# First stage of a two-layer graph kernel: Gram in two passes, parts of the norms from fp32 words, means on GpSimd

**Profile.** The page is one execution under the profiler, slowest core; times in us unless marked ns, Lnnn a source line. Parts: engine busy times, 40 slices in busy tenths (PEclk is TensorE's granted clock), DMA queues, the critical chain, the costliest instruction groups (busy, mean ns, idle before and its releaser), DMA issues.

```text
span 1068.5 us, 19143 instructions
## 1 busy us (share of the span) xinstructions
PE 960.4 (90%) x6772; PEld 538.5 (50%) x6772; DVE 782.4 (73%) x1701; ACT 604.8 (57%) x1047; POOL 235.1 (22%) x239
## 2 busy tenths in 40 slices
PE   3799899455779999999999999999999999999994
PEld 1355456332435555555555555555555555555552
DVE  6878856999854667767786776777777687777666
ACT  6677675998245455545555555554555555555421
POOL 2455555001311211211121121112112111111100
PEclk9999999867689999999999999999999999999997
DMA  7333630000011111322222232223223222322202
GB/s 255 107 116 119 238 118 1 1 1 0 1 39 31 21 21 51 79 69 61 65 68 76 60 85 65 61 65 82 63 65 84 60 63 64 83 65 53 82 1 79
DMA packets 98834, 72.62 MB, mean 68 GB/s; under 512 B 71988, under 2 KB 72116, under 8 KB 98740
## 3 DMA queue, kind: packets, MB, share of 16 engines
q1 hardware_dynamic: 98740, 71.39, 23.4%
HBM read 37.81 MB, written 16.78 MB: 51 GB/s over the span
## 4 chain that ended last, share of the span: by engine, by line
PE 66%; DVE 3%; issue 1%; ACT 0%; DMA 0%; POOL 0%; DVEq 0%
PE bank L1280 22%; PE bank L1281 21%; PE bank L1282 21%; PE bank L1464 3%; DVE arena L1134 1%; DVE xr L1253 0%; ACT arena L748 0%; DMA arena<-arena 0%; DVE arena L1143 0%; DVE arena L1161 0%; DVE arena L1228 0%; DVE arena L1216 0%; DVE xr L1140 0%; DVE arena L1229 0%; DVE arena L1213 0%
## 5 line engine op out<-in xcount | busy, mean ns | idle before, releaser
L422 POOL TENSOR_TENSOR arena<-arena 128x512 f16<-128x512 f32 x64 | 84.4, 1319 | 539.1 <-ACT arena L567 458.1
L1280 PE MATMUL bank<-arena 128*128 128x128 f16 (+2 forms) x832 | 195.2, 258 | 7.7 <-DVE arena L1134 5.1
L1281 PE MATMUL bank<-arena 128*128 128x128 f16 (+2 forms) x832 | 194.9, 258 | 0.0
L1282 PE MATMUL bank<-arena 128*128 128x128 f16 (+2 forms) x832 | 190.8, 258 | 0.0
L1134 DVE SCALAR_TENSOR_TENSOR arena<-bank,arena 128x512 f16<-128x512 f32 x128 | 88.0, 688 | 75.6 <-ACT arena L748 75.6
L748 ACT ACTIVATE arena<-bank 128x512 f16<-128x512 f32 x128 | 76.3, 596 | 109.9 <-PE bank L1282 109.7
L1280 PEld LDWEIGHTS bank<-arena 128*128 128x128 f16 x832 | 81.7, 98 | 54.3 <-issue 14.9
L1281 PEld LDWEIGHTS bank<-arena 128*128 128x128 f16 x832 | 81.8, 98 | 36.1 <-issue 1.1
L1280 PE MATMUL bank<-an_hi,arena 128*128 128x512 f16 x244 | 93.6, 384 | 6.4 <-issue 4.0
L1280 PE MATMUL bank<-wvo_hi,arena 128*128 128x512 f16 x256 | 97.5, 381 | 0.2 <-DMA arena<-arena 0.2
L1281 PE MATMUL bank<-wvo_lo,arena 128*128 128x512 f16 x256 | 97.4, 380 | 0.0
(11 more groups left out here) (254 smaller groups left out, 2183.7 us busy)
## 6 DMA issues: line engine op xcount, KB each, us to landing
xr<-in_x SPq DMA_DIRECT2D x19, 1024.0 KB, 5.4
out_x<-xr SPq DMA_DIRECT2D x64, 256.0 KB, 3.1
xr<-in_x SPq DMA_DIRECT2D x48, 256.0 KB, 3.1
arena<-arena SPq DMA_TRANSPOSE x128, 2.5
xr<-in_x SPq DMA_DIRECT2D x2, 512.0 KB, 4.2
raw<-in_L_gnn_W_lang SPq DMA_DIRECT2D x1, 1024.0 KB, 7.7
raw<-in_L_gnn_W_grav SPq DMA_DIRECT2D x1, 1024.0 KB, 10.2
raw<-in_L_gnn_W_V SPq DMA_DIRECT2D x1, 1024.0 KB, 13.1
```

The costliest lines, as they stand in the source:

```text
L422: gp.tensor_tensor(h_lo[j % 2], hf[j % 2], h_hi[j % 2], ALU.subtract).then_inc(hlo_ok, 1)
L1280: mm(out_, lh, rh, start=start, stop=False, **kw)
L1281: mm(out_, lh, rl_, start=False, stop=False, **kw)
L1282: return mm(out_, ll, rh, start=False, stop=stop, **kw)
```

**Old kernel.**

- time, median of 3: 1068.06 us
- profiled execution: its own time, its span: 1070.46 us, 1068.5 us
- TensorE busy: 960.4 us (90%)
- VectorE busy: 782.4 us (73%)
- ScalarE busy: 604.8 us (57%)
- GpSimd busy: 235.1 us (22%)
- mean granted clock of TensorE: 0.958 of full
- the last tiles of the first stage: around 180 us

**Computes.**

```python
h = jnp.maximum(_layernorm(x, axis=-1), 0.0)          # over the 512 nodes
xn = jnp.transpose(h, (2, 0, 1))                      # 512 x 64 x 128
x_norm = xn / jnp.maximum(jnp.linalg.norm(xn, axis=-1, keepdims=True), 1e-12)
mean_sim = jnp.einsum('nbl,mbl->nm', x_norm, x_norm) / B
_, idx = jax.lax.top_k(mean_sim, k + 1)               # k = 153; self removed, k kept
...
An = dinv[:, None] * A * dinv[None, :]                # A: mean_sim where kept
x = x + einsum('sd,sbl->dbl', An, einsum('nbl,lo->nbo', xn, adj)) + bias
# second layer on layernorm(x): two kernels of attention kind, V and O weights
```

**Change tried.**

- The Gram takes hi·hi for the upper blocks, hi·lo for the blocks above the diagonal, and hi·lo for the diagonal and the blocks below it into spare columns of the same banks and bank 7. At the end these cross blocks are copied to SBUF and added to the upper blocks with fp32 products against the identity (the diagonal also straight).
- A tile is normalised 12 entries behind instead of 13; high and low halves come two slots later, and the Gram 4 behind the broadcast instead of 3. The buffers go from 4 to 5 and 6.
- The bf16 parts of the norms are the high halves of fp32 words, read in place; the selector `pick` has 4 blocks (one for each 128 columns), so a broadcast is four matmuls, and it is built ahead of the first statistics.
- The product -mean/std moves from VectorE to GpSimd, for 4 tiles at a time.

```diff
-LAG = 13
-GRAM_LAG = 3
+LAG = 12
+BACK_LAG = 2
+GRAM_LAG = 4
+XN_BUF = 5
+PART_BUF = 6
...
+            def rstd_of(s, half):
+
+                pool.wait_ge(s_vareps, 2 * s + half + 1)
                 settle(pool)
-                gp.tensor_tensor(cols(rstd_all, step_ * S1, S1), var_eps, minus_half[:, 0:S1], ALU.pow).then_inc(s_rstd, 1)
+                at = half * G
+                b = s * S1 + at
+                gp.tensor_tensor(nmr_all[:, b:b + G], moments[:, at:at + G, 0], minus_one[:, 0:G], ALU.mult).then_inc(s_minus, 1)
+                gp.tensor_tensor(rstd_all[:, b:b + G], var_eps[:, at:at + G], minus_half[:, 0:G], ALU.pow).then_inc(s_rstd, 1)
+                pool.wait_ge(s_minus, 2 * s + half + 1)
+                pool.wait_ge(s_rstd, 2 * s + half + 1)
+                gp.tensor_tensor(nmr_all[:, b:b + G], nmr_all[:, b:b + G], rstd_all[:, b:b + G], ALU.mult).then_inc(s_nmr, 1)
...
             for i in range(NC):
-                act.wait_ge(gram_done, i + 1)
+                act.wait_ge(gram_done, min(i + 2, NC))
+                sc.copy(cross[i], CROSS[i]).then_inc(cross_ok, 1)
+            for i in range(NC):
+                act.wait_ge(sim_full, i + 1)
                 sc.activation(sim[:, i, i * P:N], GRAM[i], ACT.Relu,
                               scale=1.0 / (B * XN_SCALE * XN_SCALE)).then_inc(upper, 1)
...
-            def high_part_r(s):
+            def parts_r(s):
                 dve.wait_ge(newton, s * 3 + 3)
-                ve.tensor_copy(r_high, rr).then_inc(r_split, 1)
-                dve.wait_ge(r_split, s * 3 + 1)
                 ve.scalar_tensor_tensor(out=rm, in0=r_high, scalar=is_lower[:, 0:1], in1=rr, op0=ALU.mult,
                                         op1=ALU.subtract).then_inc(r_split, 1)
-
-            def lower_parts_r(s):
-                dve.wait_ge(r_split, s * 3 + 2)
-                ve.tensor_copy(r_mid, rm).then_inc(r_split, 1)
-                dve.wait_ge(r_split, s * 3 + 3)
-                for c in range(NC):
-                    rows, at = slice(32 * c, 32 * c + 32), (s % 2) * N + c * P
-                    ve.scalar_tensor_tensor(out=r_parts[rows, at:at + P], in0=r_mid[rows, :], scalar=is_lower[rows, 1:2],
-                                            in1=rm[rows, :], op0=ALU.mult, op1=ALU.subtract).then_inc(r_done, 1)
+                dve.wait_ge(r_split, s + 1)
+                ve.scalar_tensor_tensor(out=r_parts[:, s % 2 * P:(s % 2 + 1) * P], in0=r_mid, scalar=is_lower[:, 1:2], in1=rm,
+                                        op0=ALU.mult, op1=ALU.subtract).then_inc(r_done, 1)
...
-            ve.tensor_copy(pick[:], own_row[:].unsqueeze(2).to_broadcast([P, S1, P])).then_inc(pick_ok, 1)
...
+            ve.tensor_copy(pick.rearrange("p c k m -> p (c k) m"),
+                           own_row[:].rearrange("p c k -> p (c k)").unsqueeze(2).to_broadcast([P, NC * S1, P])).then_inc(pick_ok, 1)
...
-                mm(RB[j % 2][:], pick[:, j, :], rhs, start=True, stop=True).then_inc(rb_mm, 1)
+                for c in range(NC):
+                    last = mm(RB[q % 2][:, c * P:(c + 1) * P], pick[:, c, j, :], r_of_step[:, par, :, 1],
+                              start=True, stop=True)
+                last.then_inc(rb_mm, 1)
...
                 for i in range(NC):
-                    if i and stop:
+                    own, diag_end = hi[:, i * P:(i + 1) * P], (i + 1) * P
+                    last = mm(GRAM[i], own, hi[:, i * P:N], start=start and i == 0, stop=stop, skip_group_check=True)
+                    if i < NC - 1:
+                        last = mm(GRAM[i][:, P:], own, lo[:, diag_end:N], start=False, stop=stop, skip_group_check=True)
+                    last = mm(CROSS[i], own, lo[:, 0:diag_end], start=start, stop=stop, skip_group_check=True)
+                    if stop:
                         last.then_inc(gram_done, 1)
-                    last = split_product(GRAM[i], (hi[:, i * P:(i + 1) * P], lo[:, i * P:(i + 1) * P]),
-                                         (hi[:, i * P:N], lo[:, i * P:N]), start, stop)
-                last.then_inc(gram_done if stop else xn_free, 1)
...
+            pe.wait_ge(cross_ok, NC)
+            for i in range(NC):
+                for c in range(i, NC):
+                    at = slice((c - i) * P, (c - i + 1) * P)
+                    last = mm(GRAM[i][:, at], cross[c][:, i * P:(i + 1) * P], ident[:], start=False, stop=c > i,
+                              skip_group_check=True)
+                    if c == i:
+                        last = mm(GRAM[i][:, at], ident[:], cross[c][:, i * P:(i + 1) * P], start=False, stop=True,
+                                  skip_group_check=True)
+                last.then_inc(sim_full, 1)
```

More of the change, by code:

```diff
@@ L81, in adj_layers @@
         onehot = sb("onehot", [P, 32 + S1])
-        own_row = sb("own_row", [P, S1])
+        own_row = sb("own_row", [P, NC, S1])
         is_lower = sb("is_lower", [P, 2])
         ident_b = sb("ident_b", [P, P], BF16)
-        pick = sb("pick", [P, S1, P], BF16)
         minus_half = sb("minus_half", [P, P])
+        minus_one = sb("minus_one", [P, G])
         adj_f = sb("adj_f", [P, P])
@@ L130, in adj_layers @@
         hsq = [carve("one", N) for _ in range(4)]
-        xn = [carve("one", N) for _ in range(4)]
-        xn_hi = [carve("one", N // 2, F16) for _ in range(4)]
-        xn_lo = [carve("one", N // 2, F16) for _ in range(4)]
+        hsq_all = arena[:, RING * N:RING * N + 4 * N]
+        xn = [carve("one", N) for _ in range(XN_BUF)]
+        xn_hi = [carve("one", N // 2, F16) for _ in range(PART_BUF)]
+        xn_lo = [carve("one", N // 2, F16) for _ in range(PART_BUF)]
         stats = carve("one", 6 * S1).rearrange("p (k s) -> p k s", s=6)
@@ L137, in adj_layers @@
         ss, rl, r0, ra, rr, rm = [carve("one", P) for _ in range(6)]
-        r_high, r_mid = [carve("one", P // 2, BF16) for _ in range(2)]
-        r_parts = carve("one", N, BF16)
+        r_high, r_mid = [t.bitcast(BF16).rearrange("p (m h) -> p m h", h=2)[:, :, 1] for t in (rr, rm)]
+        r_parts = carve("one", 2 * P)
+        r_of_step = r_parts.bitcast(BF16).rearrange("p (s m h) -> p s m h", s=2, h=2)
+        pick = carve("one", NC * S1 * P // 2, BF16).rearrange("p (c k m) -> p c k m", c=NC, k=S1)
         h1t_hi = [carve("two", N * G // 2, F16).rearrange("p (c m) -> p c m", c=NC) for _ in range(2)]
@@ L219, in adj_layers @@
         GRAM = [bank[i][:, 0:N - P * i] for i in range(NC)]
+        CROSS = [bank[1][:, N - P:N], bank[2][:, N - 2 * P:N], bank[3][:, N - 3 * P:N], bank[7][:, 0:N]]
+        cross = [hsq_all[:, i * (i + 1) // 2 * P:(i + 1) * (i + 2) // 2 * P] for i in range(NC)]
         RB = [bank[4], bank[5]]
@@ L380, in _ @@
             gp.memset(minus_half[:], -0.5).then_inc(consts, 1)
+            gp.memset(minus_one[:], -1.0).then_inc(consts, 1)
+            pool.wait_ge(consts, 2)
             gp.memset(exponent[:], 0x7F800000).then_inc(consts, 1)
@@ L401, in low_part @@
                 pool.wait_ge(xn_free, q + 1)
[L402 to L416, removed]
+                gp.tensor_tensor(xn_lo[q % PART_BUF], xn[q % XN_BUF], xn_hi[q % PART_BUF], ALU.subtract).then_inc(xlo_done, 1)
+            rstd_of(0, 0)
+            rstd_of(0, 1)
+            for n in range(B + LAG + BACK_LAG):
+                if n // S1 + 1 < NS and n % S1 == 4:
+                    rstd_of(n // S1 + 1, 0)
+                if 0 < n // S1 < NS and n % S1 == 0:
+                    rstd_of(n // S1, 1)
+                if n >= LAG + BACK_LAG:
+                    low_part(n - LAG - BACK_LAG)
             def h_low(b, j):
@@ L480, in make_h_1 @@
                 b = s * S1 + k
[L481 to L485, removed]
+                if k % G == 0:
+                    act.wait_ge(s_nmr, 2 * s + k // G + 1)
                 if not isinstance(b, int) or b >= RING:
@@ L506, in inverse_norm, with back, slot @@
                 sc.activation(r0, rl, ACT.Exp, scale=-0.5).then_inc(r0_done, 1)
-            def back(q, j):
+            def back(q):
                 act.wait_ge(xn_done, q + 1)
                 act.wait_ge(xn_free, q + 1)
[L511 to L531, removed]
+                sc.copy(xn_hi[q % PART_BUF], xn[q % XN_BUF]).then_inc(xhi_done, 1)
+            def slot(n):
+                s, k = n // S1, n % S1
+                if 0 <= n - LAG - BACK_LAG < B:
+                    back(n - LAG - BACK_LAG)
+                if n + 2 < B:
+                    make_h_1((n + 2) // S1, (n + 2) % S1)
+                if n + 1 < B:
+                    square((n + 1) // S1, (n + 1) % S1)
+                if k == 0 and 0 < s <= NS:
+                    inverse_norm(s - 1)
+                if s == NS and 0 < k <= 4:
+                    if k == 1:
+                        act.wait_ge(w_in, 64)
+                    w = k - 1
+                    sc.activation((t_hi + t_lo)[w][:].rearrange("p c m -> p (c m)"), raw[w][:].rearrange("p c m -> p (c m)"),
```

(126 more changed lines are left out.)

43 lines of the change are left out of this document (5 added, 38 removed).

**Predicted.** The prediction took TensorE to set the pace of the first stage, with ScalarE a floor close below. Its sum was 1068 - 14 (48 slots) - 3 (last 16) + 4 (end) + 2 (start) = 1057 us, range 1050 to 1066.

**Outcome.** Change in run time: -1.1%.

The changed kernel takes 1056.28 us (median of four runs, 1055.5 to 1056.64) against 1067.94 us on the same chips: ratio 0.9890, 95% interval 0.9873 to 0.9907, or 11.7 us less. The profiled execution took 1056.58 us, span 1054.8 us. The profiled execution of before was 2.4 us above its own median, so differences read from the two traces come out about 2 us too large over the whole span.

What follows compares the result with a forecast made beforehand.

Steps and rivals of the forecast that it cites:

- shorter slots: First stage, both halves running: a slot falls from 2.50 to 2.20 us, and 48 such slots save 14 us.
- the last ones: Last 16 slots of the first stage, TensorE 39.52 of 40 us busy: 0.21 us saved each, 3 us.
- the end: Between last Gram and similarity: four copies out of PSUM and 14 fp32 products of 128 columns add about 4 us.
- the start: Before the first statistics: the selector, four times larger and now built ahead of them, costs about 2 us.
- the split into terms: Per slot in the first stage: 0.21 us from fewer Gram columns, plus most of a 0.20 us wait from the chain.
- the Gram's 512 fewer columns: TensorE in the first stage: Gram from 3840 to 3328 columns per tile, saving about 0.21 us a slot.
- a small rest to the chain: VectorE, squares to parts: some 2 us shorter each 8 slots, covering most of the broadcast's 0.20 us wait a slot.
- TensorE sets the pace: First stage, 60 to 140 us: TensorE, 36.87 of 40 us busy, was taken to set the 2.50 us slot.
- The price of the products: At the end: 14 fp32 products of 128 columns, priced from four that took 0.61 us, within about 4 us.
- The rival: Slower, 0.12: moving data from every second bf16 at half pace, GpSimd delays statistics and low halves, slots 2.5 us, 1073 us.

**Why the prediction was right, and where its steps were off.**

**The time and the sum.** The forecast was 1057 us, as 14 us from shorter slots, 3 us from the last ones, less 4 us at the end and 2 us at the start. Measured were 1056.28 us. That the sum came within 1 us is partly luck. Read from the two traces, the shorter slots brought 14.7 us up to the 49th broadcast, as forecast. The last 15 slots brought nothing instead of 3 us (29.7 us in both kernels), the start brought 3.1 us instead of costing 2 us, and the end took 4.6 us instead of 4. That makes 13.2 us, and 0.5 us more came behind it; the profiled execution of the kernel before was slower than its median, which accounts for 2 us of the difference to the measured 11.7 us. In the last slots TensorE was held by waits too: 2.3 us of them where before there were 0.5 us; the rest of that miss is open.

**The main cause.** It is the shorter chain that makes the bf16 parts of the norms on VectorE once in 8 tiles. With that part of the change alone (parts read in place, the selector and the broadcast in four products that go with them), and the lags, buffers, Gram and means of before, the kernel took 1060.29 us, ratio 0.9922 (0.9905 to 0.9939), about 8 of the 11.7 us. TensorE's waits for these parts were 11.1 us over the stage before, 2.7 us of them ahead of the first broadcast, and none in that run, where TensorE was busy 80 of 80 us from 60 to 140 us. The first broadcast came 2.7 us earlier, and the time from the first to the last one fell by 7.3 us. The chain went from 5.46 to 1.32 us: two casts and three of four operations on 32 rows went, and with them the statistics of two tiles and a normalisation that stood between its halves. The broadcast in four products is no cause: it takes as long as the old one (0.32 and 0.31 us to the next matmul).

**The step that failed: the split into terms.** The prediction gave most of the slot's gain to the Gram's 512 fewer columns (0.21 us a slot) and a small rest to the chain, as two terms of which each counts by itself. The columns don't. The two-pass Gram alone took 1070.96 us, ratio 1.0022 (1.0012 to 1.0031), slower than before. While TensorE waited for the parts, lighter work meant longer waits (13.7 us instead of 11.1), and TensorE ran at 1.2 GHz for a while after four of them, which cost up to 6.8 us. With the wait gone, the Gram is worth its columns: on top of everything else it moved 1060.45 to 1056.28 us (ratios 0.9924 and 0.9890, intervals of 0.9910 to 0.9939 and 0.9873 to 0.9907). A busy share of 92% had been read as "TensorE sets the pace"; what stood between the columns and the time was a wait of 1.6 us once in 8 slots. Not run was the two-pass Gram with the new parts at the old lags and buffers, so whether it needs the deeper buffers is open.

**Why the columns brought 4 us and not 13.** Slots with no wait went from 2.32 to 2.10 us, as forecast. From first to last broadcast that saved only 6.7 us (140.4 us with three products, 133.7 us with two passes), because TensorE's waits rose from 1.1 to 7.6 us, 5.4 of them for GpSimd's low halves. The addition at the end took 3.2 us of the rest (16.3 against 19.5 us from the last broadcast to the search).

**The end.** 4 us were forecast and 4.6 us measured, by another split: 3.2 us for copies and products, and 1.6 us because the Gram is 4 entries behind the broadcast and not 3, which the sum had not priced (from the last broadcast to the search 14.7 us in the kernel with the new parts alone, 16.3 us with the new lags and the old Gram, and one such Gram is 1.6 us of matmuls). The price of the products came out low: it was taken from transposes, each one matmul record, four in 0.61 us, while each fp32 product shows as two records, and the 14 took 3.4 us.

**The start.** A cost of 2 us was forecast for the larger selector. It takes 2.28 us, but lies almost wholly in the time in which VectorE waited for the first tile: the first statistics start at 5.01 us instead of 4.70 us. The first broadcast came at 27.0 us instead of 30.1 us, because the first parts are made by the short chain too: they were ready 0.8 us behind the last step of 1/norm (25.68 and 24.90 us), before 6.0 us behind it (29.99 and 24.02 us). The term had the wrong sign; with the new parts alone the first broadcast is at 27.4 us, so the lag of 12 is not the reason.

**The rival.** It held that moving data from every second bf16 would stream at half pace and GpSimd would hold back the low halves, for 1073 us (1068 and its 6 us of additions make 1074). The first half did not happen: four products of 128 columns with that stride take 0.32 us to the next matmul, and one of 512 columns took 0.31 us before. The Trainium skill, in "SBUF — State Buffer", section "Door 1: The DMA port swizzle", has up to 8 bf16 as a stride without a penalty; this trace, with a stride of 2, agrees. The second half did happen, at 5.4 us. With the means back on VectorE the wait was 1.2 us and the time 1055.11 us, ratio 0.9875 (0.9859 to 0.9891), within noise of the changed kernel. That part of the change has no gain that shows.

**The lag of 12.** The old parts and the lag don't go together: with the old parts put back the changed kernel took 1080.32 us, and with a lag of 13 beside them 1070.49 us, where ScalarE waits 16.1 us in 80 us for a place in the ring of 16 tiles. How much the lags and the deeper buffers bring on their own was not run. Beside the new parts and the old Gram they bring nothing: the kernel with everything but the Gram (1060.45 us, ratio 0.9924) and the one with the parts alone (1060.29 us, ratio 0.9922) don't differ. In their traces the former is 2 us faster up to the 49th broadcast and 3 us slower from there to the search.

**What to carry to other kernels.**

A busy share of over 90% doesn't make an engine the limit: a wait that comes once in 8 rounds can set the pace, and until it is gone, lighter work on the busy engine can turn into longer waits, and here into a lower clock. When two parts of a change meet on one path, price the order in which they take effect, not their sum, and ask which engine waits next. In a pipeline with a fixed order on each engine, look at where an operation stands in the list: splitting a short chain over two slots puts whole tiles of other work into it.

**What the runs showed of the hardware.**

**TensorE's clock fell inside a busy stage, and the length of one wait does not tell when.** In the kernel with the two-pass Gram alone the granted clock went to 0.50 (1.2 GHz) after waits of 2.08, 2.27, 1.72 and 1.72 us, and stayed at 1.00 after those of 1.68 and 1.56 us. In the kernel before it stayed at 1.00 after five waits of 1.56 to 1.60 us. In the changed kernel with the old parts of the norms it fell after five waits of 2.4 to 2.9 us, but not after one of 2.44 us and not after the longest, where the next product of 512 columns had its length of full clock:

```profile
171.14 0.39 PE L1272 MATMUL bank<-arena,pick 128*128 128x512 bf16 x1 [3.20 <-DVE arena L821]
```

What decides is not shown by these runs. At the low clock the same product of 512 columns took 0.61 us instead of 0.39 us.

**The clock column is not to be trusted at the start.** The windows show 1.00 from 0 us on. But in the kernel before, products of 512 columns took 0.58 to 0.63 us until 36 us, as at 1.2 GHz, and 0.38 to 0.39 us from 38 us on; in the changed kernel they took 0.38 us from 34.7 us on. So the wait of 2.7 us ahead of the first broadcast, at about 30 us, says nothing of what a wait does to a full clock.

```profile
34.25 0.61 PE L1309 MATMUL bank<-arena,pick 128*128 128x512 bf16 x1
```

**Small VectorE operations stretch to the end of a GpSimd operation.** In the changed kernel VectorE and GpSimd show, in their timelines:

```profile
89.62 0.69 DVE L822 SCALAR_TENSOR_TENSOR arena<-arena,bank 128x512 f32<-128x512 f32 x1 [0.26 <-ACT arena L520]
90.23 1.06 DVE L803 TENSOR_TENSOR arena<-arena 128x128 f32<-128x128 f32 x1
91.33 0.29 DVE L805 SCALAR_TENSOR_TENSOR arena<-arena 128x128 f32<-128x128 f32 x1
91.65 1.14 DVE L807 SCALAR_TENSOR_TENSOR arena<-arena 128x128 f32<-128x128 f32 x1
...
93.31 1.17 DVE L811 SCALAR_TENSOR_TENSOR arena<-arena,is_lower 128x128 f32<-128x128 bf16 x1
```

```profile
88.86 2.29 POOL L418 TENSOR_TENSOR arena<-arena 128x512 f16<-128x512 f32 x2
91.42 1.22 POOL L418 TENSOR_TENSOR arena<-arena 128x512 f16<-128x512 f32 x1 [0.28 <-ACT arena L520]
93.16 1.16 POOL L418 TENSOR_TENSOR arena<-arena 128x512 f16<-128x512 f32 x1 [0.52 <-ACT arena L520]
```

L803, L807 and L811 end at 91.29, 92.79 and 94.48 us, each 0.14 to 0.16 us after GpSimd's low half of that moment (91.15, 92.64 and 94.32 us), and take 1.1 us. L805 starts just before the next of them (91.33 against 91.42 us) and takes 0.29 us. L822, with its second input in PSUM, takes 0.69 us here with GpSimd at work all the while, and no more than that elsewhere. The Trainium skill, in "SBUF — State Buffer", section "Who interferes with whom", says that a VectorE instruction with two SBUF inputs contends with a GpSimd instruction that reads SBUF, and one with at most one such input, outside the two-port modes, does not; this trace agrees. The casts that the change drops have one input each and were stretched as well: in the kernel before, the first took 0.86 us at 84.36 us, ending 0.08 us after a low half of GpSimd, and 0.21 us at 26.10 us; whether they ran in such a mode the trace does not show. So a step of the norms' chain can cost three to four times its own length when it meets GpSimd. How much of the gain comes from that was not measured by itself.
